# Gram products of a tile in two halves instead of four quarters

## The edit

The Gram products of a tile are issued in two parts of 128 matmuls, not in four of 64. For the odd tile the first part stands between lookups 4 and 5 and the second between lookup 6 and the transposes. For the even tile the first part stands between the first lookup of the next step and the transposes, the second after the second lookup; `transposes(n, 0)` in the even half so follow 128 Gram matmuls where they followed 64. The tile NT - 1, whose parts stand one behind the other, has the same matmuls in the same order as before. No other instruction changes.

```diff
-NG = 4
+NG = 2
@@ first_half(i)
                 if i >= 1:
                     gram_products(odd, 0)
                 lookup(i, 5)
-                if i >= 1:
-                    gram_products(odd, 1)
                 transposes(n, 0)
-                if i >= 1:
-                    gram_products(odd, 2)
                 if i >= 2:
                     layer_two(i - 2, 0)
                 lookup(i, 6)
                 if i >= 1:
-                    gram_products(odd, 3)
+                    gram_products(odd, 1)
                 transposes(n, 1)
@@ second_half(i)
                 lookup(i + 1, 0)
                 gram_products(even, 0)
                 transposes(n, 0)
+                lookup(i + 1, 1)
                 gram_products(even, 1)
-                lookup(i + 1, 1)
-                gram_products(even, 2)
-                gram_products(even, 3)
                 transposes(n, 1)
                 lookup(i + 1, 2)
```

## What the kernel has to compute

```python
e = jnp.stack([tbl_f[ids[:, f]] for f in range(26)], axis=1)      # 2048 x 26 x 128
sd = jnp.einsum('bfd,bd->bf', e, dense)
ss = jnp.einsum('bfd,bgd->bfg', e, e)
z = jnp.concatenate([dense, sd, ss[:, iu, ju], dense], axis=1)    # pairs above the diagonal
h = jnp.maximum(z @ W_top1 + b_top1, 0.0)                         # 512
h = jnp.maximum(h @ W_top2 + b_top2, 0.0)                         # 256
y = h @ W_top3
```

## Baseline

| | |
|---|---|
| Time, median of 3 | 416.09 us (415.53 to 417.01) |
| Profiled execution, its own time | 417.26 us |
| Its span | 415.2 us |
| Mean granted TensorE clock | 0.967 |
| TensorE matmul busy | 354.7 us (85%) |
| VectorE busy | 261.5 us (63%) |
| ScalarE busy | 194.3 us (47%) |
| GpSimd busy | 253.5 us (61%) |
| Gram products (L378) on the chain that ended last | 13% |

### One profiled run, no edit

The page is one execution under the profiler, slowest core; times in us unless marked ns, Lnnn a source line. Parts: engine busy times, 40 slices in busy tenths (PEclk is TensorE's granted clock), DMA queues, the critical chain, the costliest instruction groups (busy, mean ns, idle before and its releaser), DMA issues.

```text
span 415.2 us, 14015 instructions
## 1 busy us (share of the span) xinstructions
PE 354.7 (85%) x6329; PEld 327.6 (79%) x6329; DVE 261.5 (63%) x277; ACT 194.3 (47%) x300; POOL 253.5 (61%) x266
## 2 busy tenths in 40 slices
PE   0878978789998999799989999899988999858685
PEld 0767867678997898688978898789978899758574
DVE  3999886668647875668546865678647854831210
ACT  4347355355535364445454363545455552654311
POOL 6888777777777777777777657676666654000100
PEclk9999999789999999999998999999999999999859
DMA  8992254222223223222223113222222212100100
GB/s 195 231 236 70 54 139 123 69 62 56 62 73 77 60 53 80 68 68 54 62 77 78 48 39 84 55 63 54 55 66 69 51 36 64 21 9 8 23 13 1
DMA packets 21463, 29.14 MB, mean 70 GB/s; under 512 B 6624, under 2 KB 15358, under 8 KB 21404
## 3 DMA queue, kind: packets, MB, share of 16 engines
q0 software_dynamic: 8288, 16.84, 16.3%
q1 hardware_dynamic: 11852, 9.58, 9.9%
q10 hardware_dynamic: 1264, 1.84, 1.6%
HBM read 25.08 MB, written 0.01 MB: 60 GB/s over the span
## 4 chain that ended last, share of the span: by engine, by line
PE 71%; DVE 17%; ACT 4%; issue 4%; DMA 2%; SPq 1%; ACTq 0%; DVEq 0%
PE ps_t L345 18%; PE ps_t L346 16%; PE ps_g L378 13%; PE ps_g L398 12%; DVE onehot L683 9%; PE ps_t L355 6%; DVE gram L234 4%; PE ps_g L411 4%; PE ps_id L322 2%; DVE tab_lo L691 2%; PE ps_g L421 1%; DMA gram<-in_tbl 1%; SPq L268 1%; ACT vec L513 1%; ACT vec L505 1%
## 5 line engine op out<-in xcount | busy, mean ns | idle before, releaser
L303 POOL DMA_INDIRECT rows<-in_tbl,ids_all x256 | 250.9, 980 | 95.5 <-issue 72.6
L683 DVE TENSOR_TENSOR onehot<-ps_id,entry_f 125x1024 fp32r<-125x1024 f32 x160 | 188.6, 1218 | 35.1 <-PE ps_id L322 20.5
L345 PE MATMUL ps_t<-onehot,tab_hi 125*128 125x256 f32 x640 | 170.6, 300 | 35.5 <-DVE onehot L683 28.8
L346 PE MATMUL ps_t<-onehot,tab_lo 125*128 125x256 f32 x640 | 163.1, 288 | 0.0
L345 PEld LDWEIGHTS ps_t<-onehot,tab_hi 125*128 125x128 f32 x640 | 125.5, 196 | 44.3 <-issue 18.2
L346 PEld LDWEIGHTS ps_t<-onehot,tab_lo 125*128 125x128 f32 x640 | 126.1, 197 | 1.7
L505 ACT COPY vec<-ps_t 128x512 f32<-128x512 f32 (+1 forms) x80 | 78.5, 1030 | 34.9 <-PE ps_t L355 33.4
L378 PE MATMUL ps_g<-vec 128*26 128x26 f32 x4096 | 54.2, 192 | 8.8 <-issue 4.5
L378 PEld LDWEIGHTS ps_g<-vec 128*26 128x26 f32 x4096 | 44.9, 103 | 20.3 <-issue 10.7
L234 DVE COPY gram<-ps_g 26x832 f32<-26x832 f32 x32 | 32.8, 1024 | 44.1 <-PE ps_g L378 43.7
L513 ACT COPY vec<-ps_t 128x512 f32<-128x512 f32 x25 | 29.9, 1195 | 49.8 <-PE ps_t L346 49.7
(11 more groups left out here) (48 smaller groups left out, 258.2 us busy)
## 6 DMA issues: line engine op xcount, KB each, us to landing
rows<-in_tbl,ids_all POOLq DMA_INDIRECT x256
gram<-in_tbl SPq DMA_DIRECT2D x6, 448.0 KB
vec<-in_tbl SPq DMA_DIRECT2D x4, 448.0 KB
wraw<-in_W_top ACTq DMA_DIRECT2D x7, 256.0 KB, 4.1
zh_lo<-gram SPq DMA_DIRECT2D x32, 36.0 KB
rows_d<-in_r_dense_features SPq DMA_DIRECT2D x32, 32.0 KB
zh_lo<-gram SPq DMA_DIRECT2D x16, 31.5 KB
zh_lo<-gram SPq DMA_DIRECT2D x15, 28.0 KB
```

Of the source, the lines that this page charges most:

```text
L303: pool.indirect_dma_start(out=rows[:, n % TS, k, slot, :], out_offset=None, in_=tables[f], in_offset=bass.IndirectOffsetOnAxis(ap=ids_all[ ...
L345: nc.tensor.matmul(o, tab_hi[0:PK, x, b, :], onehot[0:PK, part, k, :], start=(b == 0), stop=False)
L346: last = nc.tensor.matmul(o, tab_lo[0:PK, x, b, :], onehot[0:PK, part, k, :], start=False, stop=(b == NK - 1))
L683: last = nc.vector.tensor_tensor(onehot[0:PK, part], ps_id[0:PK, x % 2:x % 2 + 1, :].broadcast_to((PK, HK, SB)), entry_f[0:PK, part * HK:( ...
```

## Measured

| | before | changed |
|---|---|---|
| Median | 416.55 us (415.53 to 417.48) | 426.29 us (423.95 to 427.54) |
| Profiled execution, its own time | 417.26 us | 427.54 us |
| Its span | 415.2 us | 425.6 us |
| Mean granted clock | 0.967 | 0.967 |

A forecast was written before the change was run, and what follows sets the result against it. The prediction took TensorE's nearly continuous stream, with two fences set by VectorE (first layer, lookup 7), as the bound. It summed 416.1 + 4.2 (even half) - 2.8 (odd tiles) = 417.5 us, between 412.5 and 420.5.

The forecast's parts named there:

- The even half: Even tile's transposes follow two quarters instead of one, so the first layer starts later: 4.2 us added over six steps.
- the path: From the even half's transposes through ScalarE's split, VectorE's one-hots and eviction to the first layer: 0.6 to 0.7 us later.
- the slack: Ahead of the first layer: none on that path; the rival had slack in most steps, giving 412.5 us.
- the price of 0.7 us: Delay of the even half's transposes behind one more quarter, passed to the first layer in six steps: 4.2 us.
- The odd half: Odd tile's Gram products and transposes before lookup 7: 0.4 us saved in each of seven tiles, 2.8 us.
- two block edges: Edges the odd tile loses between Gram products and lookups: an estimated 0.09 us saved each.
- a faster start behind the transposes: Transposes followed by a lookup take 0.42 us, between Gram blocks 0.64: about 0.22 us gained per half step.
- The products and their evictions stay the same: Gram products and evictions of both tiles: unchanged; only block edges and the order around the transposes change.
- The clock: Granted clock, at half speed for some microseconds after longer waits: can shift either sum by one or two microseconds.

## Review

### Why the prediction was wrong

**The main cause.** The change made the kernel 9.7 us slower (416.55 to 426.29 us). About 6 us come from the odd tile: its first run of 128 Gram products stands where SyncE issues the even tile's pair moves, and takes 3.0 us in five of six steps and 3.3 us in one, where the same run takes 1.74 us without them; the 1.3 us are more than the block edges give back and more than the quarters lost beside the same moves. With the odd tile alone in halves the kernel took 422.95 us (+6.4). About 4 us come from the even tile: the transposes come later, by 0.5 us in three of six steps and by more in the others, VectorE's eviction with them, and TensorE idles ahead of the first layer, 0.92 us in four steps and 0.42 us in one. With the even tile alone in halves it took 420.48 us (+3.9). With both taken away by order (the transposes first, SyncE's transfers held past the odd tile's products), the halves kept, it took 414.02 us beside 417.25 us of the kernel before.

**The even half: the path was right, the size in part luck.** The prediction followed the transposes through ScalarE's split and VectorE's one-hots to the eviction that the first layer waits for, found no slack, and put the delay at 0.7 us in six steps, 4.2 us. With the even tile alone in halves the kernel took 3.9 us more, and putting the transposes ahead of the products took 4.4 us off the changed kernel, with the wait gone: the path is shown. But both the delay and the slack were read from one step, and the price of 0.7 us failed. In three steps the first 128 products took 1.31 to 1.36 us where 64 had taken 0.78 to 0.87 us, so the transposes came 0.5 us later, not 0.7, and in two of these steps the first layer did too. The kernel before did have slack in three of the six steps: VectorE's eviction ended 0.22, 0.51 and 0.95 us ahead of the first layer there, not 0.10 us, and in the step with 0.95 us nothing was lost. One step went the other way: a stop of 1.27 us inside its products made that half step 1.6 us longer.

**The odd half: this step failed.** The prediction counted two block edges and a faster start behind the transposes as 0.4 us saved in each of seven odd tiles, 2.8 us in all, and held that "The products and their evictions stay the same". The sign was wrong: with this part alone the kernel took 6.4 us more where 2.8 us less were forecast. The edges are saved: the transposes followed by layer two take 0.36 us to the next start, not 0.58 to 0.64 us. But a Gram product isn't a fixed cost. Its two instructions are used up in 10 to 13 ns, against 120 ns for a lookup's, and the stream can't keep that pace for long. In the block of 3.0 us, 59 weight loads ran back to back; then came gaps of 0.22, 0.49, 0.19 and 0.20 us in which nothing that the profile shows held the engine. In the changed kernel a block of 128 without SyncE's transfers took 1.2 to 1.9 us, but for two that stopped once for 1.3 and 1.9 us; with the transfers it took 3.0 to 3.3 us. In all, the six odd half steps took 80.1 us with the odd tile alone in halves and 74.5 us before.

**The profile before had it.** Its quarters took 0.66 us at best. In the step whose moves and loads were issued from 248.99 to 255.98 us, the quarter at 251.2 us took 1.20 us, with a gap of 0.42 us after 59 weight loads, and the one at 256.1 us, with the last loads issued but still landing, took 1.15 us; the one at 254.7 us stood among them too and took only 0.79 us. The prediction never compared equal quarters with each other. Four quarters of that step took 3.81 us, the two halves 4.74 us. Behind lookup 4, beside the same moves, 64 products took 1.20 us and 128 took 3.00 us, so the second 64 cost 1.8 us. That short blocks between slow instructions let the supply recover fits these numbers; no run tried other lengths.

**What is shown, and what isn't.** Shown: with SyncE's transfers held past the first block, that block fell from 3.0 to 1.72 us and the second, beside which they then ran, rose from 1.74 to 2.42 us or more in five of six steps; with them held past both, both took about 1.7 us. Not shown: by what way they slow TensorE. With the pair moves cut to one row each the block stayed at about 3.05 us in four steps, but there the loads of the dense rows had come onto it; in a fifth, with the small moves alone beside it, a stop of 0.40 us stayed. SyncE's issuing and its packets stay as candidates, the bytes of the moves hardly. Nor did a run hold SyncE's transfers with the products left in quarters, so that the 414.02 us may owe as much to that order as to anything in the halves.

The Trainium skill, "Runtime: NRT & Kernel Launch", section "Instruction fetch mechanics", says that an engine's instructions are fetched by a DMA queue of its own in blocks of 16 KiB, 256 instructions, and that the cost of going from one block to the next is mostly hidden. The trace agrees on the size: the instruction queue moved 0.82 MB in 50 packets, 16.4 KB each. By that page's figure, as an estimate, one half of a tile, 128 weight loads and 128 matmuls, uses up one such block. A block that lands late is not what the gaps here wait for. In the changed kernel's step at 212.0 us the 128 products took 3.00 us with gaps of 0.28, 0.49, 0.20 and 0.20 us, and the window from 210.5 to 215.3 us has no packet of the instruction queue (q8), only those of the gathers (q0) and of SyncE (q1):

```profile
q0 software_dynamic: 112, 0.25, 20.0%
q1 hardware_dynamic: 275, 0.12, 10.7%
```

In the step at 258.74 us such a packet started at 261.0 us, behind the first three gaps, which came after nearly the same counts of loads (59, 85 and 90, there 59, 86 and 91).

**The clock.** In one step the granted clock was 0.50, the 1.2 GHz level, from 166 to 168 us, behind a Gram block that had stopped twice for over 0.4 us; a lookup took 3.72 us there instead of 2.33 us. The mean granted clock was 0.967 in both profiled executions, and the kernel before had such stretches too (0.57 from 90 to 94 us), so it doesn't explain the difference.

### What to carry to other kernels

A run of very short instructions can't be priced by its fastest block: compare equal blocks in the trace, and where some take twice the time, look at which transfers run beside them before making the run longer. Before moving a small piece of work behind a larger one, follow who waits for the small piece, and in more than one step; here transposes 0.5 us later made the first layer 0.5 us later where there was no slack, and cost nothing where there was 0.95 us. When long runs are wanted, put DMA issues beside slow instructions: that order, with the transposes first, turned +2.3% into -0.7%.

### What the runs showed of the hardware

- The same 128 pairs of weight load and 26-column matmul took 1.2 to 1.9 us at full granted clock without SyncE's transfers beside them, often 1.33 or 1.74 us, and 3.0 us with them; what parts 1.33 from 1.74 us wasn't tried.
- In the six disturbed blocks of the changed kernel the gaps between weight loads were 0.19 to 0.30 us or 0.49 to 0.52 us long, and the first came after 59 to 68 weight loads. With hardly any bytes moved by SyncE a gap of 0.40 us still came.
- No packet of the instruction queue was under way around one of these blocks (210.5 to 215.3 us), and it took 3.00 us like the others.
- Lookup matmuls, one start in 0.12 us, weren't slowed by the same DMAs: lookup 5 took 2.24 us with SyncE's issues beside it (261.7 to 264.0 us) and 2.24 us without (68.0 to 70.2 us).
